# Layer 1 of a graph network in one stage by slots of one block, and its rotation list at the start of the program

**Profile.** The page is one execution under the profiler, slowest core; times in us unless marked ns, Lnnn a source line. Parts: engine busy times, 40 slices in busy tenths (PEclk is TensorE's granted clock), DMA queues, the critical chain, the costliest instruction groups (busy, mean ns, idle before and its releaser), DMA issues. The chain is left out here.

```text
span 5129.6 us, 60629 instructions
## 1 busy us (share of the span) xinstructions
PE 3342.7 (65%) x13676; PEld 2502.6 (49%) x13677; DVE 2419.7 (47%) x4980; ACT 1493.6 (29%) x3348; POOL 2212.2 (43%) x2426
## 2 busy tenths in 40 slices
PE   0122289982789999925877775677777246677762
PEld 0121189971367777723555543455555134455541
DVE  3100056665445555565555552444444734444446
ACT  0000034431111221202333323444444134444442
POOL 2777710000055555504666753445455034545550
PEclk9555589996867777766778876666666566666665
DMA  2000000002133333302333322222222122222220
GB/s 83 2 1 1 1 1 2 2 1 50 50 89 93 96 96 92 97 24 74 104 104 106 105 78 76 73 70 75 71 73 75 28 73 73 76 74 76 76 76 30
DMA packets 213406, 313.65 MB, mean 61 GB/s; under 512 B 101899, under 2 KB 155112, under 8 KB 212965
## 3 DMA queue, kind: packets, MB, share of 16 engines
q0 software_dynamic: 99072, 243.36, 17.4%
q1 hardware_dynamic: 114275, 69.65, 5.2%
HBM read 288.69 MB, written 26.03 MB: 61 GB/s over the span
## 5 line engine op out<-in xcount | busy, mean ns | idle before, releaser
L1248 POOL DMA_INDIRECT t_rows<-table_h,t_istage x896 | 850.0, 949 | 810.5 <-PE t_pso L1348 479.6
L1348 PE MATMUL t_pso<-t_rows,t_hot 125*125 125x272 f32 (+1 forms) x1792 | 662.3, 531 | 6.6 <-issue 2.6
L1013 POOL DMA_INDIRECT s_rows<-table_k,s_istage x448 | 424.1, 947 | 306.0 <-DVE alpha L1152 179.0
L1013 POOL DMA_INDIRECT a_msg<-table_v,a_istage x448 | 463.6, 1035 | 196.5 <-issue 130.7
L1348 PEld LDWEIGHTS t_pso<-t_rows,t_hot 125*125 125x125 f32 x1792 | 445.2, 261 | 116.4 <-issue 8.9
L370 POOL DMA_INDIRECT rotation_list<-r_pstage,r_istage x400 | 393.5, 984 | 132.5 <-issue 129.3
L1727 PE MATMUL a_pso<-a_msg,a_hot 125*125 125x256 f32 x896 | 300.7, 493 | 152.4 <-DVE x L1685 137.0
L1116 PE MATMUL s_psq<-acc,s_hot 125*125 x896 | 391.8, 613 | 0.0
L532 PE MATMUL r_psn<-r_neu 128*128 128x128 f32 x768 | 166.1, 300 | 330.3 <-issue 201.4
L509 ACT COPY r_neu<-r_psn 128x384 f32<-128x384 f32 (+2 forms) x448 | 184.3, 418 | 645.1 <-remote 396.4
L1393 DVE TENSOR_TENSOR acc<-acc,t_pso 125x272 f32 (+1 forms) x448 | 192.9, 431 | 373.9 <-PE t_pso L1348 164.8
(11 more groups left out here) (400 smaller groups left out, 5887.4 us busy)
## 6 DMA issues: line engine op xcount, KB each, us to landing
t_rows<-table_h,t_istage POOLq DMA_INDIRECT x896
s_attr<-in_attr_t SPq DMA_DIRECT2D x224, 62.5 KB
a_attr<-in_attr_t SPq DMA_DIRECT2D x224, 62.5 KB
s_rows<-table_k,s_istage POOLq DMA_INDIRECT x448
a_msg<-table_v,a_istage POOLq DMA_INDIRECT x448
table_h<-d_stage SPq DMA_DIRECT2D x50, 132.8 KB
rotation_list<-r_pstage,r_istage POOLq DMA_INDIRECT x400
rotation_list<-l_pad SPq DMA_DIRECT2D x1, 4806.0 KB
```

The lines of the kernel that those rows point to most:

```text
L1013: pool.indirect_dma_start(out=rows[:, b, u, 0:D], out_offset=None, in_=table, in_offset=bass.IndirectOffsetOnAxis(ap=istage[:, h, at:at + ...
L1248: pool.indirect_dma_start(out=rows[:, h, s, :], out_offset=None, in_=table, in_offset=bass.IndirectOffsetOnAxis(ap=istage[:, h, s:s + 1], ...
L1348: mm = pe.matmul(ps_o[b % 2][0:P, at:at + mw], hot[:, h, b * G + u, :], rows[0:P, h, b * G + u, 0:mw], start=u % PAIR == 0, stop=u % PAIR ...
```

**Starting point.**

| | before |
|---|---|
| median of 3 runs | 5119.27 us (5098.53 to 5123.07) |
| the profiled execution | 5131.37 us, span 5129.6 us |
| TensorE busy | 3342.7 us, 65% of the span |
| VectorE, GpSimd, ScalarE busy | 2419.7, 2212.2, 1493.6 us |
| mean granted clock of TensorE | 0.711 of 2.4 GHz |
| read from and written to device memory | 288.69 MB, 26.03 MB |

**Computes.**

```python
k_e = k[src] + e                       # e = edge_attr @ We.T
v_e = v[src] + e
alpha = einsum('ehc,ehc->eh', q[dst], k_e) / sqrt(32)
m = segment_max(alpha, dst); p = exp(alpha - m[dst]); s = segment_sum(p, dst)
out = segment_sum(v_e * (p / (s[dst] + 1e-16)), dst) + x @ Wskip.T + bskip
```

**Patch.** The diff does this:

- **Opening.** `weights_phase` goes. The list stage comes first behind the constants. Its SP queue issues, behind the padding write, x and the weights of layers 2 and 3 with semaphores of their own (`x_brought`, `w_brought`); the dense stage of layer 0 waits for x. The other loads and the 18 fold instructions go to the graph stage, between the step positions and the wait for the gathered edges. The rows b2, b3, gamma and beta are loaded at the head of the second dense stage.
- **Graph stage.** The quotient by 125, the long-row windows and what was made of them go. The chunk flags are written to device memory (`flags`, 1.8 MB) and read back by chunk, as the border flags (`lanes`) are.
- **Dense stage of layer 1.** One table of 520 numbers per node: the key (256) and value minus key, with a one behind each head (264).
- **`blend_phase`** replaces scores, softmax and messages. One gather per step fetches the whole 2,080-byte row. TensorE forms key + edge part in PSUM (attributes by We, then the key by the identity); VectorE multiplies it by the query and also adds it to (value minus key), which gives value + edge part. The maximum is found by chunk as in the attention stage, the sums carry their weights in a 33rd column per head, and `acc` is scaled where a target goes on. The attributes of a block's two pairs lie on the upper and the lower 64 partitions. The places of the targets come by a DMA that repeats them on 125 partitions instead of a product with a row of ones. Layer 3's edge parts are computed here too and written by chunk.
- **Order inside it.** Queries, keys and scores run six blocks (LEAD) ahead of the weighted sums. In each block's slot an engine does a piece of the chain of the next chunk's maximum.
- **Second dense stage.** Its opening loop first divides layer 1's sums and adds them to x (`settle`).
- **Attention stages.** Flags and border flags are read by chunk.

```diff
@@ rotation_list_phase
+                for to, at, brought in later:
+                    sp.dma_start(to, at).then_inc(brought, 16)
                 sp.wait_ge(filled, 16)
@@ graph_phase
+                dve.wait_ge(brought, 16 * len(loads))
+                dve.wait_ge(con["w_brought"], 32)
...
+                for n, (x, v, o, p) in enumerate(jobs):
+                    dve.tensor_tensor(prod[0:p, n, :], x, v, ALU.mult).then_inc(folded, 1)
+                dve.wait_ge(folded, len(jobs))
+                for n, (x, v, o, p) in enumerate(jobs):
+                    dve.tensor_reduce(o, prod[0:p, n, :].rearrange("p (h c) -> p h c", h=H), AX.X, ALU.add).then_inc(folded, 1)
                 dve.wait_ge(gathered, 128)
...
+                sp.wait_ge(flagged, 1)
+                sp.dma_start(flags, flag[:].rearrange("q c a e -> q (c a e)")).then_inc(written, 16)
@@ dense_phase
+                    if settle:
+                        m = acc[:, bass.ds(n, 1), 0:MW].rearrange("p a (h c) -> p (a h) c", h=H)[:, :, 0:C]
+                        dve.tensor_tensor(m, m, inv[:, bass.ds(n, 1), :].rearrange("p a h -> p (a h)").unsqueeze(2).to_broadcast([P, H, C]), ALU.mult).then_inc(settled, 1)
+                        dve.wait_ge(settled, n * 2 + 3)
+                        dve.tensor_tensor(x.rearrange("p (h c) -> p h c", h=H), x.rearrange("p (h c) -> p h c", h=H), m, ALU.add).then_inc(settled, 1)
+                        dve.wait_ge(settled, n * 2 + 4)
+                    dve.bn_stats(st[:, bass.ds(n, 1), :].rearrange("p a s -> p (a s)"), x).then_inc(dv, 1)
@@ blend_phase, TensorE
+                def keys(c, h, b):
...
+                    if b >= 2 or not known(c, 1):
+                        pe.wait_ge(used, n - 1)
+                    to = lambda u: ps_k[b % 2][0:P, u * D:(u + 1) * D]
+                    for w in range(PAIR):
+                        for v in range(GP):
+                            half = slice(v * ED, (v + 1) * ED)
+                            pe.matmul(to(v * PAIR + w), attr[half, b, w * P:(w + 1) * P], we[half], start=True, stop=False)
+                        for v in range(GP):
+                            u = v * PAIR + w
+                            mm = pe.matmul(to(u), ident[0:P, 0:P], rows[0:P, h, b * G + u, 0:D], start=False, stop=True)
+                    mm.then_inc(keyed, 1)
...
+                    for b in range(B):
+                        here = block_at(c, h, b + LEAD)
+                        word = words[(b + LEAD) // B - 1]
+                        if here:
+                            ask(*here, 0, word)
+                            keys(*here)
+                        if b == B - 2 and chain:
+                            pe.wait_ge(scored, (c + 2) * B)
+                            pe.transpose(peak_t, score[:, 1 - h].rearrange("p s h -> p (s h)"), ident[0:P, 0:P]).then_inc(turned, 1)
+                        if here:
+                            ask(*here, 1, word)
+                        if b == B - 1 and chain:
+                            pe.wait_ge(begun, c + 2)
...
+                        if not known(c, 0) and (b or not known(c, 1)):
+                            pe.wait_ge(added, (c * B + b) * GP)
+                        if here:
+                            part(*here)
+                        if not known(c, 0):
+                            total(c, h, b)
+                        if b == B - 2 and chain:
+                            pe.wait_ge(scanned, c + 2)
...
+                        if b == B - 1 and chain:
+                            pe.wait_ge(hotset, (c + 1) * B + 1)
+                            pe.wait_ge(peaked, c + 2)
+                            pe.matmul(factor, hot[0:1, 1 - h, 0, :], fade[:, 2], start=True, stop=True)
+                            pe.transpose(most_e, most[:], ident[:]).then_inc(returned, 1)
@@ blend_phase, VectorE
+                def offer(c, h, b):
+                    n = c * B + b
+                    dve.wait_ge(keyed, n + 1)
+                    dve.wait_ge(copied, (n + 1) * GP)
+                    mine = rows[0:P, h, b * G:(b + 1) * G]
+                    k = ps_k[b % 2][0:P, :]
+                    dve.tensor_tensor(mine[:, :, 0:D], k.rearrange("p (u d) -> p u d", u=G), asked[:, b % 2], ALU.mult).then_inc(multiplied, 1)
+                    v = mine[:, :, D:].rearrange("p u (h c) -> p u h c", h=H)[:, :, :, 0:C]
+                    dve.tensor_tensor(v, v, k.rearrange("p (u h c) -> p u h c", u=G, h=H), ALU.add).then_inc(used, 1)
...
+                        if last:
+                            add(*last, past if b == 0 else now)
+                        if kept_back:
+                            lift(*kept_back)
...
+                            message(c, h, b)
+                        if b == B - 2 and chain:
+                            dve.wait_ge(turned, e + 1)
...
+                        if here:
+                            offer(*here)
...
+                        if here:
+                            judge(*here)
@@ attend_phase, SP
                         sp.wait_ge(spreadset, (c - 1) * B)
+                        sp.wait_ge(peaked, c - 1)
                         sp.nop(nofuse=True)
-                    sp.dma_start(places[:, h], places_of[:, bass.ds(c * RUN, RUN), 1, :]).then_inc(loaded[h], 16)
+                    sp.dma_start(places[:, h], places_of[:, bass.ds(c * RUN, RUN), :]).then_inc(loaded[h], 16)
+                    load_borders(sp, borders, lane, flag, c, h, laned)
```

More of the change, by code:

```diff
@@ L619, with graph_phase @@
 LANE = RUN + 1
-def graph_phase(nc, con, g, src2, dst2, dst_e, live, rows, lanes, loads):
+def graph_phase(nc, con, g, src2, dst2, dst_e, live, targets, lanes, flags, loads, a, w):
     with phase(nc) as ph:
@@ L836, in dense_phase @@
         stage = sb("stage", [P, U, RW if layer > 1 else width])
+        moved = sb("moved", [P, U, MW]) if layer == 1 else None
+        inv = sb("inv", [P, NT, H]) if settle else None
         banks = -(-width // 512)
@@ L956, in _ @@
                 def _(sp):
+                    for to, at in loads:
+                        sp.dma_start(to, at).then_inc(brought, 16)
                     def body(i):
@@ L1065, in body @@
-                        load_attributes(nc, sp, i, b, word, attr, attr_t, attrset[b])
-                peeled(sp, ROUNDS, body)
-                sp.wait_ge(kept, B * ROUNDS)
-                sp.dma_start(edge3, parts[:].rearrange("p s h -> p (s h)")).then_inc(stored, 16)
-                sp.wait_ge(stored, 16)
+                        load_attributes(nc, sp, c, b, word, [attr[v * ED:(v + 1) * ED, b] for v in range(GP)], attr_t, attrset[b])
+                halves(sp, body)
+                for h in range(2):
+                    keep(CHUNKS - 2 + h, h)
@@ L1088, in _ @@
+                act.wait_ge(setup, 2)
+                turn(0, 0, 0)
+                for b in range(LEAD - B):
+                    ask(0, 0, b, 0)
+                    turn(0, 0, b + 1)
+                    ask(0, 0, b, 1)
+                spans(act, body)
             @block.tensor
             def _(pe):
-                def spread(i, b):
-                    n = i * B + b
-                    pe.wait_ge(loaded[b], 16 * i + 16)
-                    if b >= 2 or not opening(i):
-                        pe.wait_ge(kept, n - 1)
-                    pe.matmul(ps_b[b % 2][0:P, 0:G * P], one[:], places[:, b, :, 1, :], start=True, stop=True).then_inc(spreadset, 1)
@@ new lines, in part @@
+                def part(c, h, b):
+                    n = c * B + b
+                    if b or not known(c, 1):
+                        pe.wait_ge(lifted, n)
+                    for w in range(PAIR):
+                        for v in range(GP):
+                            half = slice(v * ED, (v + 1) * ED)
+                            at = v * 512 + MW + w * H
+                            mm = pe.matmul(ps_o[0:P, at:at + H], attr[half, b, w * P:(w + 1) * P], we3[half], start=True, stop=True)
+                    mm.then_inc(parted, 1)
@@ L1163, in attend_phase @@
+                spans(dve, body)
+                word = load_stairs(dve, g, CHUNKS - 1)
+                add(CHUNKS - 1, (CHUNKS - 1) % 2, B - 1, word)
+def attend_phase(nc, con, g, layer, acc, ntab, table, places_of, borders, edge_parts=None):
     own = layer == 2
```

877 lines of the change are left out of this document (370 added, 507 removed).

**Predicted.** Stages add up behind barriers, with TensorE longest in the new stage: 5131.4 - 47.4 - 21 - 1648.4 + 1140 + 31 = 4585.5 us profiled. The median lies 12 us lower, 4573, stated as 4575, range 4440 to 4850.

**Outcome.** The kernel now needs 12.6% less time.

The kernel after took 4471.14 us (median of 9 runs, 4459.64 to 4488.51), the kernel before, run beside it, 5121.03. The ratio is 0.8736, 95% interval 0.8716 to 0.8756: 650 us less. The forecast was 4575 (4440 to 4850), so 104 us too long: right in sign and range, with two of its terms mis-sized and one mechanism not seen. The profiled execution took 4474.0 us over a span of 4472.3.

What follows compares the result with a forecast made beforehand.

Steps and rivals of the forecast that it cites:

- Rival B: New stage: granted clock alternates as in scores and messages, 12.8 us per block, 4900 us in all; chance 0.22.
- C: New stage: wide gathers paced by bytes, 10.6 us per block on GpSimd, 4655 us in all; chance 0.12.
- The block: New stage: one block of four gathers takes 9.9 us, TensorE longest at 9.65 plus 0.25 of waits; 112 blocks.
- A: New stage: full clock, 9.2 to 10.8 us per block, 4450 to 4690 us in all; chance 0.58.
- the 9 to 10.5 named as a sign: New stage: blocks of 9 to 10.5 us in the profile after would show the forecast right.
- Start and end: New stage: 31 us; about 8 for first gathers, 18 for six closing blocks, 5 for set-up.
- The weights stage and the graph stage: Opening: weights stage goes, -47.35 us; graph stage loses quotient steps and one window set, -21 us.
- rival E: Opening: does not shorten, x lands late and list or rotation waits for all 47 us; 4622 us, chance 0.04.
- The second dense stage: Layer 1's division and addition to x move into its opening loop, all on the path: +31 us.
- Rotation and attention: Rotation's first load delayed 0 us (bounds 0 and +10); attention stages' flag reads by chunk 0 (-10 and +10).
- 4505 and 4605: New stage: total us if paired 64-row products run side by side (block 9.2) or the pairing is eaten (10.1).
- D: New stage: stalls keep TensorE at 1.2 GHz, some 19.5 us per block, 5650 us, slower than before; chance 0.04.

Runs made afterwards that it cites:

- held start: GpSimd holds the second chunk's sixteen gathers until ScalarE's second copy of the first block, against the kernel after; 4516.23 us in one execution.

**Why the prediction was right, and where it was not.**

- **Stages, and what bounds them.** Right: three stages became one, TensorE-bound, at a share of 0.89 (over 0.85 said) and a clock of 0.95 (over 0.9 said). Rival B's alternating clock did not come, nor C: 4.3 us of GpSimd per block (485.5/112), not 10.6, and 1.07 us per gather.
- **The block, 9.9 us said, 8.63 measured.** That is below the 9.2 to 10.8 which A allowed and the 9 to 10.5 named as a sign. The step that failed is TensorE's price, in three places. The pairs were taken at half their worth (0.45 us lost); the run with one half at a time shows that they are full (0.86 per block in slots, 0.6 of it in the length of a chunk), and that the clock pays as much again as the chunk shows. A changeover was priced at the weight loader's gap of 0.33 us; grouping two of them away shortens a chunk at full clock by 0.8 us, 0.1 each, so three are 0.3 and not 1.0. Eight narrow products were 0.96 and are 0.6. These are 1.5 us; the chain gives some back, as its step is 3 us longer than the others, 0.75 per block where I had 0.5. *The Trainium skill, TensorEngine Tiling (Array Packing), Key Properties, has tiles on different rows work in parallel and a change of mode drain the engine; the trace agrees with the first (0.70 against 1.13 us) and is in keeping with the second (0.1 us per change), which is too small to eat the first.*
- **Start and end, 31 us said.** 87.3 before the first weighting. I counted 8 us for the first gathers and let the engines run from there; ScalarE stood for 31 us while 32 gathers landed, 26 of them with its input finished as the profile models it, and six leading blocks at some 6.5 us each and the first chain came on top. After the start of the last weighting 7.6 us followed.
- **The weights stage and the graph stage.** Right: 47.4 us gone (rival E fell), and the graph stage is 76.8 us, 2.9 under the forecast; nothing was late behind the moved loads.
- **The second dense stage, +31 said, +38.8 measured.** The chain per tile was right: the pitch is 1.64 us (1.68 said). Missed was an instruction that the edit moved without touching its line: the clearing on GpSimd, beside the statistics in the kernel before, now waits for the settled sums and falls on VectorE's small steps, +4.6. The other 3 us lie in the matmul loop, 52.1 us from the first product on against 48.5, with 17.9 us at the 1.2 GHz level against 11.0.
- **Rotation and attention, 0 said.** The rotation's -13 us are spread of executions by the second profile of before. Of the attention stages' -17 us the 10 of the first can be spread too; for the 7 of the second it stays open whether the change, which touches these stages, has a part in them.
- **Slips in the sums.** 4505 and 4605 leave out the 0.25 us of waits that 9.9 holds; with it they are 4525 and 4625. A block of 9.2 to 10.8 gives 4497 to 4676 by itself, not 4450 to 4690. No change would need a block of 14.8 us, as the prediction's D has it, not 14.4.

The errors partly cancelled: 141 us too much for the blocks, 54 and 8 too little for start and end and for the dense stage. Without these 62 us the time would have been near 4409, below the range, so that the time fell inside it is in part luck.

**What to carry to other kernels.**

Where TensorE sets the pace, price an edit twice, once in slots and once in what it does to the granted clock: removing a fourth of its work gave 43 us of the new stage where 112 blocks of some 2 us promised over 200, partly through the clock and mostly through other waits, and filling a gap of 0.9 us per chunk with work that was due anyway gave 23. Put 64-row products on the two halves of the rows next to each other. When an edit adds a wait, look what the waiting instruction falls on in its new place. A first burst of gathers no larger than the first blocks need brought the first weighting 5 us forward here; the stage and the time did not show it.

**What the runs showed of the hardware.**

- A clearing of 5.76 us on GpSimd kept a VectorE step of 0.18 us for 4.85, to the end of the clearing. The statistics that ran beside the same clearing in the kernel before were not held (0.49 us each). *The Trainium skill, SBUF — State Buffer, Who interferes with whom, says that a tensor-scalar step can use a port that it shares with GpSimd, and that the later one is then blocked for the whole instruction; the trace agrees for that step. The second step may only have stood behind it.*
- ScalarE stood for 31, or 12 and 14 us while 32, or twice 16 gathers were under way, until TensorE's signal came, 24.3 us (second profile of after) or 7.5 us (held start) behind the modelled end of the products. *The Trainium skill, Runtime: NRT & Kernel Launch, Instruction fetch mechanics, says that an engine fetches its coming instructions over a DMA queue of its own; the trace does not bear this out as ScalarE's hold-up, since ScalarE went on 0.02 to 0.03 us behind TensorE's signal, and between 1343 and 1374 us of after the profile has no packet of instructions among the DMA queues.*
- The granted clock fell in after where TensorE had waited 2.83 us for gathered rows (TensorE's timeline): the next group's four instructions take 2.07 us, and the same group 3 us further on 1.13 again.

```profile
1608.44 0.81 PE L1217 MATMUL b_psk<-we,b_attr 64*125 64x256 f32 x4 [2.83 <-DMA b_rows<-table_kv,b_istage]
1609.19 2.07 PE L1220 MATMUL b_psk<-b_rows,con_ident 125*125 125x256 f32 x4
1611.19 1.22 PE L1217 MATMUL b_psk<-we,b_attr 64*125 64x256 f32 x4
1612.34 1.13 PE L1220 MATMUL b_psk<-b_rows,con_ident 125*125 125x256 f32 x4
```
